# Reordering the opening, the middle and the last convolutions of a four-layer conditioned residual kernel

**Profile.** One profiled execution on the slowest core, in us unless ns is written; L12 is line 12 of the kernel. 1 busy time (PEld: TensorE's weight loads), 2 busy tenths in 40 slices (PEclk: granted clock), 3 DMA queues, 4 the chain that ended last, 5 costly groups with the idle time before them and its releaser, 6 DMA issues.

```text
span 111.3 us, 2965 instructions
## 1 busy us (share of the span) xinstructions
PE 100.9 (91%) x1155; PEld 60.5 (54%) x1155; DVE 76.6 (69%) x211; ACT 52.4 (47%) x93; POOL 35.3 (32%) x68
## 2 busy tenths in 40 slices
PE   5995997999999995999999999899999999999900
PEld 2335464467447674557499565345555556666800
DVE  4138999998999988974976998612070708766850
ACT  0042687599945199998993000344232223333000
POOL 5277787378003923670000000000003030333350
PEclk9999999999999999999999999999999999999996
DMA  0955898952249900000000000028999999999451
GB/s 10 305 187 153 242 285 254 254 149 47 66 150 348 101 3 9 0 0 0 0 6 0 0 6 3 10 57 260 373 354 346 363 348 362 355 367 308 128 143 48
DMA packets 23270, 17.80 MB, mean 160 GB/s; under 512 B 11532, under 2 KB 20128, under 8 KB 23256
## 3 DMA queue, kind: packets, MB, share of 16 engines
q1 hardware_dynamic: 21040, 14.14, 42.3%
q0 software_dynamic: 1088, 2.15, 6.5%
q10 hardware_dynamic: 1128, 1.32, 3.7%
HBM read 15.42 MB, written 2.18 MB: 158 GB/s over the span
## 4 chain that ended last, share of the span: by engine, by line
PE 36%; DVE 35%; ACT 14%; DMA 5%; issue 5%; POOL 1%; POOLq 0%; SPq 0%; DVEq 0%
PE bank L1124 19%; PE bank L1295 11%; DMA slot_bc<-in_itok_B_dram 5%; PE bank L1069 5%; DVE xt L816 4%; DVE w_diag L805 3%; DVE w1t L811 2%; DVE toep L764 2%; DVE lb L879 2%; DVE la L874 2%; ACT x2t L669 2%; DVE w_diag L1014 1%; ACT toep L581 1%; ACT toep L627 1%; DVE top_i L999 1%
## 5 line engine op out<-in xcount | busy, mean ns | idle before, releaser
L537 POOL DMA_DIRECT2D out_dram<-arena x14 | 7.0, 505 | 50.4 <-DVE arena L1046 50.1
L1124 PE MATMUL bank<-w2t,x2t 128*128 128x512 f16 x96 | 22.0, 379 | 0.0
L1124 PE MATMUL bank<-xt,w1t 128*128 128x512 f16 x84 | 19.0, 379 | 1.1 <-DVE x2t L887 1.1
L1124 PEld LDWEIGHTS bank<-w2t,x2t 128*128 128x128 f16 x96 | 9.1, 98 | 10.6 <-ACT x_sb L698 0.3
L1036 DVE TENSOR_TENSOR xt<-bank,xt 128x512 f16<-128x512 f32 x8 | 5.5, 690 | 13.3 <-ACT xt L703 13.3
L1295 PE MATMUL bank<-toep,xt 128*32 128x256 f16 (+3 forms) x408 | 14.4, 292 | 0.0
L1124 PEld LDWEIGHTS bank<-xt,w1t 128*128 128x128 f16 x84 | 7.9, 98 | 10.4 <-DVE x2t L887 1.3
L1295 PEld LDWEIGHTS bank<-toep,xt 128*32 128x32 f16 x408 | 9.6, 97 | 4.7 <-issue 1.2
L703 ACT ACTIVATE xt<-bank 128x512 f16<-128x512 f32 x8 | 4.8, 595 | 11.4 <-PE bank L1069 11.4
L475 POOL DMA_INDIRECT w_blocks<-in_L_cond_weights_dram,w_index x8 | 7.9, 982 | 4.3 <-DVE w_index L788 2.1
L698 ACT ACTIVATE x_sb<-bank 128x512 f32<-128x512 f32 x8 | 4.8, 597 | 8.1 <-PE bank L1124 8.1
(11 more groups left out here) (173 smaller groups left out, 169.0 us busy)
## 6 DMA issues: line engine op xcount, KB each, us to landing
toep<-conv_kernels SPq DMA_DIRECT2D x8, 1024.0 KB, 12.6
x_sb<-in_x_dram SPq DMA_DIRECT2D x8, 256.0 KB, 3.4
arena<-in_L_cond_W_dram ACTq DMA_DIRECT2D x1, 1024.0 KB, 6.3
arena<-in_L_cond_lora_As_dram SPq DMA_DIRECT2D x32, 32.0 KB, 2.2
arena<-in_L_cond_W_dram SPq DMA_DIRECT2D x1, 1024.0 KB, 5.4
out_dram<-arena POOLq DMA_DIRECT2D x14, 64.0 KB, 5.0
out_dram<-arena SPq DMA_DIRECT2D x12, 64.0 KB, 4.4
x_sb<-in_L_cond_A_dram SPq DMA_DIRECT2D x1, 256.0 KB
```

Of the source, the lines that this page charges most:

```text
L537: pool.dma_start(out_head(t, h, 0, T), out_sb[h * NB:(h + 1) * NB, t, :]).then_inc(out_put_pool[t][h - HT // 2], 16)
L1124: last = mm(dst, lhs(a), rhs(b), start=first and i == 0, stop=final and i == n - 1)
```

**Starting point.**

| what | value |
|---|---|
| time before, median of 3 | 113.04 us (112.98 to 114.37) |
| profiled execution: time / span | 112.99 us / 111.3 us |
| TensorE busy | 100.9 us, 91% |
| VectorE / ScalarE / GpSimd busy | 76.6 / 52.4 / 35.3 us |
| TensorE busy in 7.29 to 44.40 us | 33.93 of 37.11 us |
| TensorE busy in 71.40 to 102.50 us | 31.10 of 31.10 us |
| ScalarE busy in 44.40 to 50.60 us | 6.12 of 6.20 us |
| `exp_reduce` on VectorE (L741 to L744) | 7.89 to 8.79 us |
| `add_eye` on VectorE (L775) | 8.82 us, 0.69 us long |
| first matmul of layer 1 (L1137) | 18.78 us |
| one `top_two` round (L993 to L999) | 63.35 to 64.41 us |
| last output DMA issued, end of the span | 107.84 us, 111.3 us |

**Reference program.**

```python
# x: (32, 32, 512) float32, [sample, channel, time]; four residual layers, each chosen by a per-sample index
x = x + einsum('bct,bcd->bdt', x, weights[cond])                                # layer 0: 32x32 mix of channels
x = x + einsum('bti,oi->bto', x, W) + b + 2 * (x @ lora_A[slot]) @ lora_B[slot]  # layer 1: 512x512, low rank 16
logits = einsum('btd,ed->bte', x, Wr) + 5 * one_hot(lang)                       # layer 2: 8 experts, best two
topw, topi = top_k(logits, 2); gates = sum(one_hot(topi) * softmax(topw))
x = x + einsum('btd,od->bto', x, W2) + 2 * einsum('bter,bte,eor->bto', x @ A, gates, B)
K = 2 * real(einsum('hn,hnl->hl', Cs, exp(dtA * arange(512))))                  # layer 3: kernel of a state space model
u = x * mask(length); x = x + mask * (causal_conv(u, K) + u * D)                # dt = exp(log_dt), A = -exp(log_A_real)+1j*A_imag
```

**Patch.** In the opening, the two loads into `sX` (`log_A_real`, `log_dt`) move from ScalarE's queue, behind `W1`, to SyncE's, behind `slot_bc` and ahead of the first tile of `x`; tiles 1 to 3 of `x` are issued once `W1` has landed; the last four of the 32 gathers of `lora_A` move to GpSimd. VectorE now does the whole exponential series before `add_eye`, and the index of `lora_B` after it. In the middle, half of the narrow sines moves behind two high halves of layer 1's output, the first low half moves ahead of a power of two, and the first round of top experts moves ahead of the tables' products. At the end, the last tile's `up` and `turn3` come one step earlier, the seventh convolution runs in two halves as the eighth does, and the final waits for the output change order.

```diff
@@ sync
+            sp.dma_start(sX[:, 0:N], log_A_real).then_inc(s4_in, 16)
+            sp.dma_start(sX[:, N:N + 1], log_dt.rearrange("(h a) -> h a", a=1)).then_inc(s4_in, 16)
             load_x(0)
+            sp.wait_ge(w1_in, 16)
+            for g in range(1, NG0 // 2):
+                load_x(g)
             sp.wait_ge(slot_in, 16)
...
+                    if b0 + i >= NB - LAP:
+                        break
...
-                    if b0 + i + 1 < NG0:
-                        load_x(b0 + i + 1)
+                    if b0 + i < NG0 // 2:
+                        load_x(NG0 // 2 + b0 + i)
...
-            sp.wait_ge(out_put, 16 * (HT // 2 * (NT + 1) + HT - 1))
             for t in range(NT - 1):
                 for h in range(HT // 2):
                     sp.wait_ge(out_put_pool[t][h], 16)
+            sp.wait_ge(out_put, 16 * (HT // 2 * (NT + 1) + HT - 1))
@@ gpsimd (behind the gathers of lora_B; LAP = 4)
+            pool.wait_ge(slot_in, 16)
+            regs = [pool.alloc_register(f"late_slot{i}") for i in range(LAP)]
+            pool.load(regs, slot_bc[0:1, NB - LAP:NB])
+            for i, reg in enumerate(regs):
+                row = pool.snap(reg, min_val=0, max_val=lora_A.shape[0] - 1)
+                pool.dma_start(la_sb[:, NB - LAP + i, :], ...).then_inc(la_in_pool[i], 16)
@@ scalar
             act.dma_start(w1_nat[:, :, :], W1.rearrange("(k p) i -> p k i", p=P)).then_inc(w1_in, 16)
-            act.dma_start(sX[:, 0:N], log_A_real).then_inc(s4_in, 16)
-            act.dma_start(sX[:, N:N + 1], log_dt.rearrange("(h a) -> h a", a=1)).then_inc(s4_in, 16)
...
-            for src, heads in HALVES:
+            def narrow_trig(i):
+                src, heads = HALVES[i]
                 cosine(slice(0, N), src, heads, trig_b, 0, LB)
                 sine(slice(N, P), src, heads, trig_b, 0, LB)
+
+            narrow_trig(0)
...
+                if (m, n) == (1, 0):
+                    narrow_trig(1)
...
-                if i <= NT:
+                if i < NT:
                     x3_sum(i - 1)
-                if i >= 2:
+                if i == NT - 1:
+                    x3_sum(NT - 1)
+                if 2 <= i <= NT:
                     x3t_high(i - 2)
+                if i == NT:
+                    x3t_high(NT - 1)
@@ vector
+            dve.wait_ge(s4_in, 16 * 2)
+            exp_reduce(sX[:, :], N + 1, 0, 0)
+            q = exp_series(N + 1, 0)
+            dve.wait_ge(consts, 3)
+            dve.wait_ge(w1_in, 16)
+            add_eye(eye_added1)
             dve.wait_ge(slot_in, 16)
...
-            dve.wait_ge(s4_in, 16 * 2)
-            exp_reduce(sX[:, :], N + 1, 0, 0)
-            dve.wait_ge(consts, 3)
-            dve.wait_ge(w1_in, 16)
-            add_eye(eye_added1)
-            q = exp_series(N + 1, 0)
             dve.wait_ge(w0_zeroed, 1)
             w0_blocks_of(0, 1)
...
             q = exp_series(N, 5)
+            x2_low(0)
             p2 = exp_power(N, 0)
...
-            x2_low(0)
             x2_low(1)
...
+            top_two(0)
             dve.wait_ge(mag_ready, 4)
             dve.wait_ge(trig_ready, 12)
...
-            for i in range((NT + PER - 1) // PER):
+            for i in range(1, (NT + PER - 1) // PER):
+                top_two(i)
...
+            t = NT - 2
+            finish(t, ("conv", (t, 0)), 0, T // 2)
+            finish(t, ("conv", (t, 1)), T // 2, T)
             t = NT - 1
@@ tensor
-                if i <= NT:
+                if i < NT:
                     up(i - 1)
+                if i == NT - 1:
+                    up(NT - 1)
...
-                if 2 <= i <= NT + 1:
+                if 2 <= i <= NT:
                     turn3(i - 2)
-                if 3 <= i < NT + 2:
+                if i == NT:
+                    turn3(NT - 1)
+                if 3 <= i <= NT:
                     conv(i - 3, ("conv", i - 3), 0, T)
+            conv(NT - 2, ("conv", (NT - 2, 0)), T // 2, T)
+            conv(NT - 2, ("conv", (NT - 2, 1)), 0, T // 2)
             conv(NT - 1, ("conv", (NT - 1, 0)), T // 2, T)
             conv(NT - 1, ("conv", (NT - 1, 1)), 0, T // 2)
```

More of the change, by code:

```diff
@@ L178, in cond_resid_kernel @@
         b2_nat = x_flat[:, 2 * T:3 * T].rearrange("p (k e r) -> p k e r", k=KC, e=E)
+        LAP = 4
         SLOTS = 28
@@ L258, in cond_resid_kernel @@
             add_unit(("l2", t), (7, 0, 1, 6)[t % 4])
-            add_unit(("x3t", t), 2)
             if t < NT - 1:
+                add_unit(("x3t", t), 2)
+            if t < NT - 2:
                 add_unit(("conv", t), 4 + t % 2)
@@ L263, in cond_resid_kernel @@
             add_unit(("gt", i), 3)
+        add_unit(("x3t", NT - 1), 0)
+        add_unit(("conv", (NT - 2, 0)), 7)
+        add_unit(("conv", (NT - 2, 1)), 4 + (NT - 2) % 2)
         add_unit(("conv", (NT - 1, 0)), 3)
@@ L313, in cond_resid_kernel @@
         d_in = sem("d_in")
+        la_in_pool = [sem(f"la_in_pool{i}") for i in range(LAP)]
         la_in = [sem(f"la_in{j}") for j in range(NGA)]
@@ L434, in _ @@
             t = NT - 1
-            sp.wait_ge(out_ready, NT)
+            sp.wait_ge(out_ready, NT + 1)
             for h in range(HT // 2):
                 sp.dma_start(out_head(t, h, 0, T // 2), out_sb[h * NB:(h + 1) * NB, t, 0:T // 2]).then_inc(out_put, 16)
-            sp.wait_ge(out_ready, NT + 1)
+            sp.wait_ge(out_ready, NT + 2)
             for h in range(HT // 2):
                 sp.dma_start(out_head(t, h, T // 2, T), out_sb[h * NB:(h + 1) * NB, t, T // 2:T]).then_inc(out_put, 16)
-            sp.wait_ge(out_put, 16 * (HT // 2 * (NT + 1) + HT - 1))
             for t in range(NT - 1):
@@ L485, in _ @@
                                         in_offset=bass.IndirectOffsetOnAxis(lb_index[:, j:j + 1], 0)).then_inc(lb_in[j], 16)
+            pool.wait_ge(slot_in, 16)
[3 more added lines that the diff above has]
+                row = pool.snap(reg, min_val=0, max_val=lora_A.shape[0] - 1)
+                pool.dma_start(la_sb[:, NB - LAP + i, :],
+                               lora_A[bass.ds(row, 1)].rearrange("s (p k) r -> p (s k r)", p=P)).then_inc(la_in_pool[i], 16)
             pool.wait_ge(steps_ready, 4)
@@ L534, in _ @@
             for t in range(NT - 1):
-                pool.wait_ge(out_ready, t + 1)
+                pool.wait_ge(out_ready, t + 1 if t < NT - 2 else NT)
                 for h in range(HT // 2, HT):
@@ L538, in _ @@
                                    out_sb[h * NB:(h + 1) * NB, t, :]).then_inc(out_put_pool[t][h - HT // 2], 16)
-            pool.wait_ge(out_ready, NT + 1)
+            pool.wait_ge(out_ready, NT + 2)
             pool.dma_start(out_head(NT - 1, HT - 1, T // 2, T),
@@ L590, in la_high @@
             def la_high(j):
-                act.wait_ge(la_in[j], 16 * GA)
+                act.wait_ge(la_in[j], 16 * (GA if j < NGA - 1 else GA - LAP))
+                if j == NGA - 1:
+                    for i in range(LAP):
+                        act.wait_ge(la_in_pool[i], 16)
                 B = slice(j * GA, (j + 1) * GA)
@@ L708, in _ @@
                     gh_high(turn_step.index(i))
-                if i <= NT:
+                if i < NT:
                     x3_sum(i - 1)
-                if i >= 2:
+                if i == NT - 1:
+                    x3_sum(NT - 1)
+                if 2 <= i <= NT:
                     x3t_high(i - 2)
-            act.wait_ge(out_ready, NT - 1)
+                if i == NT:
+                    x3t_high(NT - 1)
+            act.wait_ge(out_ready, NT)
             for h in range(HT // 2):
@@ L717, in _ @@
             t = NT - 1
-            act.wait_ge(out_ready, NT)
+            act.wait_ge(out_ready, NT + 1)
             for h in range(HT // 2, HT):
                 act.dma_start(out_head(t, h, 0, T // 2), out_sb[h * NB:(h + 1) * NB, t, 0:T // 2]).then_inc(out_put, 16)
-            act.wait_ge(out_ready, NT + 1)
+            act.wait_ge(out_ready, NT + 2)
             for h in range(HT // 2, HT - 1):
@@ L789, in _ @@
                                    ALU.mult, ALU.add).then_inc(w0_index_ready, 1)
[L790 to L797, removed]
             def w0_blocks_of(g0, g1):
@@ L824, in _ @@
             add_eye(eye_added1)
-            q = exp_series(N + 1, 0)
+            dve.wait_ge(slot_in, 16)
+            dve.wait_ge(consts, 2)
+            link(V.tensor_tensor(slot_own[:, :, :], slot_bc[:, :].rearrange("p (g b) -> p g b", g=NGA),
+                                 lora_mask[:, :].unsqueeze(1).to_broadcast([P, NGA, GA]), ALU.mult))
+            link(V.reduce_sum(slot_sum[:, :], slot_own[:, :, :], axis=mybir.AxisListType.X))
+            V.scalar_tensor_tensor(lb_index[:, :], slot_sum[:, :], R * WS / 2.0, lane_mod[:, 1:2].to_broadcast([P, NGA]),
+                                   ALU.mult, ALU.add).then_inc(lb_index_ready, 1)
+            V.tensor_tensor(half_mask[:, :], lora_mask[:, 0:G0], lora_mask[:, G0:GA], ALU.add).then_inc(half_mask_ready, 1)
             dve.wait_ge(w0_zeroed, 1)
@@ L976, in _, with top_two @@
```

(34 more changed lines are left out.)

**Effect.** Run time went up by 1.6%.

| | before | after |
|---|---|---|
| time, median of 6 | 113.01 us (112.60 to 114.86) | 114.75 us (114.51 to 116.04) |
| ratio after / before | | 1.0164, 95% interval 1.0109 to 1.0219 |
| profiled execution: time / span | 112.99 / 111.3 us | 116.04 / 114.4 us |
| mean granted TensorE clock, profiled | 0.992 | 0.964 |
| mean granted clock, all 6 executions | not recorded | 0.964 to 0.979 |

A forecast was written before the change was run, and what follows sets the result against it. TensorE, almost never idle from layer 1's first matmul (18.78 us) to the convolutions, was taken as the bound; 113.0 - 1.4 - 0.45 - 0.3 + 1.2 = 112.1, stated as 111.8 us as `sX` may land earlier, range 109.6 to 113.2.

The forecast's parts named there:

- The opening: Start of the kernel: transposes of `W1` start near 10.75 instead of 9.57 us, so layers 0 and 1 start 1.2 us later.
- The landing: Opening: `sX`, behind `slot_bc` (7.28 us) in one queue, lands near 7.5 us if the queue keeps its order.
- The terms as written: Opening: after `sX` lands near 7.5, VectorE needs 0.9 + 1.51 + 0.69 us for reduction, series and identity before the transposes.
- the transposes start later, and what follows shifts by as much: Opening: transposes start near 10.75 instead of 9.57 us, and layer 0, with layer 1 behind it, starts 1.2 us later.
- A way to slower: Strongest slower case: `sX` lands near 8.5, opening loses 2.2 us, ScalarE keeps back most of the middle's gain; 113.8 us.
- The middle: From layer 1 on: earlier first low half and gated rows close two TensorE waits; 1.4 us gained.
- Both waits of TensorE that were named: Middle: 1.12 us at 44.42 for layer 1's first low half, 0.48 us at 71.39 for the gated rows.
- ScalarE does the same work: Middle: ScalarE's work from 39 to 54 us is unchanged, which may keep back a little of the gain.
- The end: Last tiles: a half convolution feeds VectorE sooner, 0.45 us gained, and reordered final waits, 0.3 us.
- a half convolution gives VectorE work 1.2 us sooner, after which TensorE's last half sets the end: End: VectorE, running 3.0 us without a gap from 104.26, gets work about 1.2 us sooner; 0.45 us gained.
- The new order of the final waits: End: taking the final waits in the other order gains 0.3 us.

**Why the prediction was wrong.**

The main cause of the loss is the opening: VectorE's addition of the identity to `W1`, on which the transposes of `W1` and TensorE's work behind them wait, was put behind the whole exponential series, and so came 1.75 us later (10.57 instead of 8.82 us). With the identity alone moved back ahead of the series, and everything else of the change kept, the ratio to before fell from 1.0164 to 1.0006 (0.9965 to 1.0047).

- **The opening was seen, and sized too small: 1.2 us said, 2.85 us measured at the first matmul of layer 1 in an execution of 114.63 us** (21.63 against 18.78 us), and 4.08 in one of 116.04. The mechanism was right as far as it went: in that trace `slot_bc` and the two loads into `sX` landed in the order of their issues, at about 7.2, 7.6 and 7.9 us, and the identity came later. Two terms failed.
  - *The landing.* It was put at about 7.5 us, which fits the first of the two loads, but VectorE waits for both. The transposes started 1.67 us later (11.24 against 9.57) where 1.2 were forecast. The terms as written, 7.5 + 0.9 + 1.51 + 0.69, even give 10.60 us for this start, and not the 10.75 that was used.
  - *TensorE's speed, the larger one.* The step "the transposes start later, and what follows shifts by as much" took it for given. But the idle time ahead of the transposes grew from 1.35 to 3.0 and 4.2 us, the granted clock fell to 0.50 (1.2 GHz) there, and the 16 transposes took 3.69 and 3.60 instead of 2.20 us: a term that the sum did not have.
- **Late start and low clock were told apart.** With the identity just as late, but 28 instead of 18 warm-up matmuls, two traced executions kept the clock at 1.00; their transposes took 2.2 us, layer 1 began 1.45 and 1.51 us later than before, and their times were 113.45 and 113.33 us. From the start of the transposes to layer 1 these two took 8.89 and 8.91 us, the one of 114.63 us 10.39. So the clock is 1.5 of its 2.85 us, about half, and the late start the other half. That the low clock cost this much is shown. What brought it down is not: the longer idle time is the likely reason, but with the new opening alone TensorE was idle for 3.50 us and kept 1.00, and with the longer warm-up seven of ten executions were as slow as the changed kernel's (114.64 us and more), and none of these was traced.
- **A way to slower was named, with a mechanism that had the smaller part.** It was said that `sX` would land at 8.5 us and ScalarE would keep back the middle's gain, ending at 113.8. The load landed at 7.94 and 8.02, and ScalarE kept back 0.66 us of the middle; the rest of the loss was the clock, which this way did not have. The stated range ended at 113.2, below the 113.8 of this case.
- **The middle: 1.4 us said, 0.94 and 0.92 measured.** Both waits of TensorE that were named, 1.12 and 0.48 us, are gone. A new one of 0.66 us stands ahead of the down-projection, whose bank is freed by the low half of `b2t`; VectorE writes that half behind other work that had waited 2.19 us for ScalarE, and ScalarE was no earlier than before (31.98 us after layer 1's first matmul, against 31.86). The prediction had noted that ScalarE does the same work, without following it to that wait. With the identity moved back, and layer 1 about as early as before (19.06 us), the middle's gain was only 0.60 us.
- **The end: 0.75 us said, 0 to 0.3 measured.** The step "a half convolution gives VectorE work 1.2 us sooner, after which TensorE's last half sets the end" failed. VectorE came to the seventh tile 0.50 us sooner, counted from the first up-projection (32.37 against 32.87 us), and then needed 1.59 instead of 1.34 us for it in two halves, so 0.25 us was left. It still sets the end: it works from 104.13 to 110.16 us almost without a gap and ends 1.37 us after TensorE (1.38 before). The new order of the final waits, forecast at 0.3 us, gained nothing that the traces show: from VectorE's last instruction to the end of the span it took 4.00 to 4.24 us in the five traces with the new end, 3.76 to 4.04 in the three with the old one. With the old end put back, on top of the identity moved ahead, the ratio was 1.0005 against 1.0006. The Trainium skill ("VectorE: DVE Perf Modes", The TRN2 errata) gives a float32 add of N elements as (N + 151) / 0.96 ns, an estimate of 424 ns for 256 and 691 ns for 512; the adds of VectorE's last steps took 0.42 to 0.43 and 0.69 us, which agrees.

Cut at layer 1's first matmul and at the first up-projection, the execution of 114.63 us lost 2.85 us in the opening and gained 0.92 in the middle and 0.23 at the end: 1.70 us in all, its span being 113.0 us against 111.3.

**What to carry to other kernels.**

Ask of every instruction that is moved ahead on an engine what stands behind it and who waits for that: here independent work of 1.50 us was put before the one small addition (0.69 us) on which the matrix engine's whole stretch hung. When a reordering lengthens TensorE's idle time, price the matmuls behind the gap at half the clock as well as at the full one, because the loss can double, as it did here; and read the clock of a stretch before comparing its durations. Splitting an engine's last steps pays only if the pieces start sooner by more than they cost: here 0.50 us sooner for 0.25 us more work on VectorE, the engine that sets the end.

**What the runs showed of the hardware.**

- The clock did not fall behind every long idle stretch. Idle for 3.0 and 4.2 us ahead of the transposes, TensorE was granted 0.50 in both traces of the changed kernel, from about 2.3 us into the gap in one and only 0.2 us after the transposes' start in the other; after 3.5 us in the kernel with the new opening alone it was still granted 1.00, and so it was after 0.76, 1.35 and 1.69 us in other traces. What decides it these runs do not show. The Trainium skill ("TensorE: Matmul & The Clock Gate", What's actually happening) says that the clock is gated between 1.2 and 2.4 GHz by how busy the array has recently been, and that the moment varies from run to run; the two levels and the scatter agree with these traces.
- The warm-up's own length varied: its 18 matmuls took 6.88 us in one trace of the changed kernel and 5.63 us in the other, and this moved the idle time behind it from 3.0 to 4.2 us. At first they follow each other 0.43 us apart, up to about 7.0 us in the one and 4.4 us in the other, and closer behind that, although the granted clock reads 1.00 through all of it: a reading of 1.00 has to be held against durations.
- Once it had fallen, the low clock lasted 6.8 us in one execution (10.6 to 17.4 us) and 3.4 us in the other (11.5 to 14.9 us), and this is most of the 1.4 us between their times: layer 1 began 1.23 us apart.
